# A graph kernel's first edge layer: one more tile of sender rows by one-hot matmul, scaled rows written once

## What was changed

In every fourth round (b == 0) six tiles are gathered instead of seven: tile `EXTRA` = 3 of the first chunk is no longer fetched, and its place in the ring is cleared. Its sender rows come from a second look-up (`look_more`), with a key load, one-hots (`hot_more`) and a selection (`select_more`) of its own. The second copy of the scaled rows, `t`, is gone; `turn` reads `gx` instead. As each half of a pair of chunks now lies in its own rows of `gx`, one transpose of 128 columns becomes two ordinary matmuls of 64 columns with the identity.

```diff
+EXTRA = TILES - 1
+def gathered(b):
+    return PER - 1 if b == 0 else PER
...
     for j in range(PER):
+        if n % QUAD == 0 and j == EXTRA:
+            continue
         pool.indirect_dma_start(
...
+                v.memset(gr[:, :, :, :].rearrange("p (m b) j d -> p m b j d", b=QUAD)[:, :, 0, ring_place(EXTRA), :], 0.0).then_inc(lo_step, 1)
...
-        t = many(QUAD, "t", [P, TILES, 2, D])
+        more_key, more_hot = sb("more_key", [P, P], F16), sb("more_hot", [P, KEYS], BF16)
...
+                def more_keys(n):
+                    if n.back(QUAD).exists():
+                        sp.wait_ge(more_hot_ok, n.m)
+                    sp.dma_start(more_key[:, :], key_v[bass.ds(n.n, 1), EXTRA, :].broadcast_to([P, P])).then_inc(more_in, 16)
...
+                    if n.b == 1:
+                        more_keys(n.back(1))
...
                     wait(pe, x_ok, n)
+                    if n.b == 0:
+                        pe.wait_ge(more_ok, n.m + 1)
                     for c in range(2):
                         to = agg_ps[0:XROW + XG, WIN * c:WIN * c + WIN]
...
                     wait(pe, x_ok, n.back(1))
+                    if n.b == 1:
+                        pe.wait_ge(more_ok, n.m + 1)
                     for c in range(KEYS // P):
...
+                def look_more(n):
+                    pe.wait_ge(more_hot_ok, n.m + 1)
+                    wait(pe, x_ok, n)
+                    for c in range(KEYS // P):
+                        for k in range(3):
+                            ins = nc.tensor.matmul(x_ps[:, 0:TOPS * X_DIM], more_hot[:, P * c:P * c + P], x_parts[:, k, c, :],
+                                                   start=c == 0 and k == 0, stop=c == KEYS // P - 1 and k == 2)
+                    ins.then_inc(more_looked, 1)
...
                     for i in range(TILES):
-                        ins = nc.tensor.transpose(t_ps[:, P * i:P * i + P], t[n.b][:, i, :, :].rearrange("p c d -> p (c d)"),
-                                                  ident[:, :])
+                        for c in range(2):
+                            ins = nc.tensor.matmul(t_ps[D * c:D * c + D, P * i:P * i + P], gx[n.b][:, i, c, 0:D], ident[:, :],
+                                                   start=True, stop=True)
                     ins.then_inc(turned, 1)
...
                     encode(n.back(1))
+                    if n.b == QUAD - 1:
+                        look_more(n.back(QUAD - 1))
                     sums(n.back(4))
                     turn(n.back(4))
                     look(n.back(2))
...
-                    for to in (t[n.b][:, :, :, :], gx[n.b][:, :, :, 0:D]):
-                        ins = v.tensor_tensor(to.rearrange("p i c d -> p (i c) d"), y_ps[n.half][:, :].rearrange("p (k d) -> p k d", d=D),
-                                              rs[:, :].rearrange("p (k d) -> p k d", d=1).broadcast_to([P, 8, D]), ALU.mult)
-                    ins.then_inc(t_ok, 1)
+                    v.tensor_tensor(gx[n.b][:, :, :, 0:D].rearrange("p i c d -> p (i c) d"), y_ps[n.half][:, :].rearrange("p (k d) -> p k d", d=D),
+                                    rs[:, :].rearrange("p (k d) -> p k d", d=1).broadcast_to([P, 8, D]), ALU.mult).then_inc(t_ok, 1)
...
+                def hot_more(n):
+                    dve.wait_ge(more_in, n.m * 16 + 16)
+                    if n.back(QUAD).exists():
+                        dve.wait_ge(more_looked, n.m)
+                    for c in range(KEYS // P):
+                        ins = v.tensor_scalar(more_hot[:, P * c:P * c + P], more_key[:, :], part4[:, c:c + 1], None, ALU.is_equal)
+                    ins.then_inc(more_hot_ok, 1)
+
+                def select_more(n):
+                    dve.wait_ge(more_looked, n.m + 1)
+                    v.scalar_tensor_tensor(of_top[:, :, :], row_f[:, 0:TOPS].rearrange("p (h d) -> p h d", d=1).broadcast_to([P, TOPS, X_DIM]),
+                                           more_f[:, bass.ds(n.m, 1)], x_ps[:, 0:TOPS * X_DIM].rearrange("p (h d) -> p h d", d=X_DIM),
+                                           ALU.is_equal, ALU.mult).then_inc(more_of_top_ok, 1)
+                    dve.wait_ge(more_of_top_ok, n.m + 1)
+                    v.tensor_reduce(gx[n.b][:, EXTRA, 0, D:D + X_DIM], of_top[:, :, :].rearrange("p h d -> p d h"), AX_X,
+                                    ALU.add).then_inc(more_ok, 1)
...
                     hot(n.back(1))
+                    if n.b == 2:
+                        hot_more(n.back(2))
                     squares(n.back(2))
                     add_sums(n.back(4))
                     take(n.back(3))
+                    if n.b == QUAD - 1:
+                        select_more(n.back(QUAD - 1))
                     scaled(n.back(2))
```

More of the change, by code:

```diff
@@ L154, in gather_sender_x @@
     if n >= QUAD:
-        pool.wait_ge(g_in[n % QUAD], n // QUAD * (16 * PER))
+        pool.wait_ge(g_in[n % QUAD], n // QUAD * (16 * gathered(n % QUAD)))
     for j in range(PER):
+        if n % QUAD == 0 and j == EXTRA:
+            continue
         pool.indirect_dma_start(
@@ L1016, in scale @@
                     for b in range(QUAD):
-                        dve.wait_ge(g_in[b], (last + QUAD - 1 - b) // QUAD * (16 * PER))
+                        dve.wait_ge(g_in[b], (last + QUAD - 1 - b) // QUAD * (16 * gathered(b)))
                     rows = gr[:, first:last, :, :].rearrange("p r j c -> p (r j) c")
@@ L1022, in _ @@
                 dve.wait_ge(lists_ok, LIST_BLOCKS)
+                v.memset(gr[:, :, :, :].rearrange("p (m b) j d -> p m b j d", b=QUAD)[:, :, 0, ring_place(EXTRA), :], 0.0).then_inc(lo_step, 1)
                 v.tensor_scalar(lo_i[:, :], idx_all[:, 0:EARLY * 8], P - 1, None, ALU.bitwise_and).then_inc(lo_step, 1)
-                dve.wait_ge(lo_step, 1)
+                dve.wait_ge(lo_step, 2)
                 v.tensor_copy(lo_e[:, :], lo_i[:, :]).then_inc(lo_step, 1)
-                dve.wait_ge(lo_step, 2)
+                dve.wait_ge(lo_step, 3)
                 cuts = {EARLY - 13: (0, 0), EARLY - 12: (0, 1), EARLY - 9: (1, 0), EARLY - 8: (1, 1)}
@@ L1542, in first_layer @@
         top_i, top_f = buf["hd"][:, 0:MAX_ROUNDS].bitcast(I32), buf["hd"][:, 0:MAX_ROUNDS]
+        more_key, more_hot = sb("more_key", [P, P], F16), sb("more_hot", [P, KEYS], BF16)
+        more_f = sb("more_top", [P, MAX_ROUNDS // QUAD])
+        more_i = more_f[:, :].bitcast(I32)
         part4 = sb("part4", [P, KEYS // P])
@@ L1551, in first_layer @@
         hot_ok, looked, of_top_ok, x_ok = (sem(k) for k in ("hot_ok", "looked", "of_top_ok", "x_ok"))
+        more_in, more_hot_ok, more_looked, more_of_top_ok, more_ok = (
+            sem(k) for k in ("more_in", "more_hot_ok", "more_looked", "more_of_top_ok", "more_ok"))
         s_c, s_vm, s_diag, s_rows, prepared = (sem(k) for k in ("const_step", "vec_means", "diagonals", "vector_rows", "prepared"))
@@ L1703, in _ @@
                 encode(last.back(1))
+                look_more(last.back(QUAD - 1))
                 for k in (4, 3, 2, 1):
@@ L1812, in take @@
                         return
-                    landed(dve, g_in, n, 16 * PER)
+                    per = gathered(n.b)
+                    landed(dve, g_in, n, 16 * per)
                     held(dve, passed)
-                    v.tensor_copy(gx[n.b][:, :, :, D:D + X_DIM].rearrange("p i c d -> p (i c) d")[:, 0:PER, :],
-                                  gr[:, bass.ds((n.m & (RING // QUAD - 1)) * QUAD + n.b, 1), :, :].rearrange(
+                    v.tensor_copy(gx[n.b][:, :, :, D:D + X_DIM].rearrange("p i c d -> p (i c) d")[:, 0:per, :],
+                                  gr[:, bass.ds((n.m & (RING // QUAD - 1)) * QUAD + n.b, 1), 0:per, :].rearrange(
                                       "p a j d -> p (a j) d")).then_inc(take_ok, 1)
@@ L1937, in _ @@
                 step(v.tensor_copy(top_f, top_i))
+                step(v.tensor_scalar(more_i, idx_all[:, :].rearrange("p (q r) -> p q r", r=8 * QUAD)[:, :, EXTRA:EXTRA + 1].rearrange("p q j -> p (q j)"),
+                                     KEYS.bit_length() - 1, None, ALU.logical_shift_right))
+                step(v.tensor_copy(more_f[:, :], more_i))
                 step(v.memset(ones_d[:, :], 1.0))
@@ L1962, in _ @@
                     take(last.back(k + 1))
+                    if k == 2:
+                        select_more(last.back(QUAD - 1))
                     scaled(last.back(k))
```

## What the kernel has to compute

```python
h = jnp.maximum(_layernorm(x, axis=-1), 0.0)
x = x + _L0_gnn_ref(h, src, dst)      # first graph: agg.at[dst].add(x[src]), 16 columns per edge
h = jnp.maximum(_layernorm(x, axis=-1), 0.0)
x = x + _L1_gnn_ref(h, edge_attr_8, src, dst, ...)
# in _L1_gnn_ref, before its two message steps:
e = _ln(silu(edge_feat @ w0 + b0) @ w1 + b1, g, beta)     # 400,000 edges, 8 -> 64 -> 64
```

## Baseline

| what | value |
|---|---|
| time, median of 3 | 11509.13 us (11509.02 to 11510.28) |
| the profiled execution | 11507.93 us, span 11506.1 us |
| mean granted TensorE clock, whole span | 0.86 |
| busy, whole span | PE 8101.7, DVE 5889.7, ACT 5694.6, POOL 8554.2 us |
| 1000 to 1500 us | PE 500.00, DVE 472.27, ACT 422.06, POOL 378.07 us busy, clock 1.00 |
| 2500 to 3000 us | PE 417.88, DVE 344.23, ACT 301.94, POOL 377.93 us busy, clock 0.91 |
| look-up matmuls (L1653, 12 a round) in 500 to 750 us | 204 |
| the same in 2500 to 3000 us | 691 |
| last sums of the first layer (L1642) begin | 3567.50 us |
| `select` (L1832, L1836), mean | 622 and 829 ns |
| sums into `agg` (L1850), mean of one; copy of the gathered rows (L1815) | 275 ns; 270 ns |

### Profiler output for the unedited kernel

One profiled execution on the slowest core, in us unless ns is written; L12 is line 12 of the kernel. 1 busy time (PEld: TensorE's weight loads), 2 busy tenths in 40 slices (PEclk: granted clock), 3 DMA queues, 4 the chain that ended last, 5 costly groups with the idle time before them and its releaser, 6 DMA issues. The chain is left out here.

```text
span 11506.1 us, 199621 instructions
## 1 busy us (share of the span) xinstructions
PE 8101.7 (70%) x55867; PEld 6196.6 (54%) x55867; DVE 5889.7 (51%) x13476; ACT 5694.6 (49%) x8980; POOL 8554.2 (74%) x9018
## 2 busy tenths in 40 slices
PE   5789997888886666666666666656666666666666
PEld 4678886666664444444454455544444444444444
DVE  9989996666664444444444444433333333333333
ACT  0068885666664444444444444444444444444444
POOL 6767777777776777777777777767777777777776
PEclk8799999989997888888888888878888888888888
DMA  2323332222222333333334444332222223333332
GB/s 76 62 51 61 63 62 48 52 52 52 52 52 66 95 94 96 96 96 95 99 101 104 104 103 101 101 75 68 69 69 69 69 68 72 73 72 72 72 72 59
DMA packets 1363896, 866.30 MB, mean 75 GB/s; under 512 B 896223, under 2 KB 1049840, under 8 KB 1362557
## 3 DMA queue, kind: packets, MB, share of 16 engines
q1 hardware_dynamic: 960162, 583.07, 18.6%
q0 software_dynamic: 287776, 227.99, 12.2%
q10 hardware_dynamic: 115376, 49.25, 1.7%
HBM read 627.59 MB, written 247.78 MB: 76 GB/s over the span
## 5 line engine op out<-in xcount | busy, mean ns | idle before, releaser
L2058 POOL DMA_INDIRECT edge_blk_g<-sender_part,idx_all x6256 | 5904.3, 944 | 1996.7 <-issue 1906.1
L2112 PE MATMUL edge_blk_hps<-ident,edge_blk_g 128*128 128x128 f32 x6256 | 1221.8, 356 | 2717.5 <-DMA edge_blk_g<-sender_part,idx_all 2717.5
L157 POOL DMA_INDIRECT gather_ring<-sender_x,idx_all x2422 | 2290.1, 946 | 776.2 <-issue 773.5
L2112 PEld LDWEIGHTS edge_blk_hps<-ident,edge_blk_g 128*128 128x128 f32 x6256 | 1027.7, 249 | 3367.1 <-DMA edge_blk_g<-sender_part,idx_all 3365.9
L2200 DVE SCALAR_TENSOR_TENSOR agg<-edge_blk_aggps,vecs,agg 64x64 f32 x1564 | 442.8, 283 | 3240.9 <-PE edge_blk_aggps L2074 3070.8
L2128 ACT ACT_TABLE_LOAD x1564 | 2006.6, 1283 | 59.8 <-ACTq L1151 31.5
L2142 ACT ACTIVATE edge_blk_h<-edge_blk_hps,vecs 128x512 f32<-128x512 f32 x782 | 537.3, 687 | 2964.9 <-PE edge_blk_hps L2112 2959.2
L2095 PEld LDWEIGHTS edge_blk_yps<-w_edge_blk,edge_blk_h 128*128 128x128 f32 x6256 | 1136.6, 254 | 65.3
L2183 DVE TENSOR_REDUCE edge_blk_red<-edge_blk_sq 128x8 f32<-128x512 f32 x782 | 536.1, 686 | 1145.0 <-ACT edge_blk_sq L2134 1128.0
L2095 PE MATMUL edge_blk_yps<-w_edge_blk,edge_blk_h 128*128 128x128 f32 x6256 | 1093.2, 333 | 0.0
L1717 ACT ACT_TABLE_LOAD x782 | 1003.3, 1283 | 33.3 <-PEq L95 19.0
(11 more groups left out here) (282 smaller groups left out, 11861.3 us busy)
## 6 DMA issues: line engine op xcount, KB each, us to landing
edge_blk_e<-edge_state SPq DMA_DIRECT2D x782, 256.0 KB
edge_state<-fl_e SPq DMA_DIRECT2D x391, 256.0 KB
edge_blk_g<-sender_part,idx_all POOLq DMA_INDIRECT x6256
edge_blk_dlb<-local_dst SPq DMA_DIRECT2D x1564, 64.0 KB
edge_state<-edge_blk_new SPq DMA_DIRECT2D x391, 256.0 KB
gather_ring<-sender_x,idx_all POOLq DMA_INDIRECT x2422
edge_blk_win<-receiver_part SPq DMA_DIRECT2D x1564, 16.0 KB
fl_attr<-attr_slots SPq DMA_DIRECT2D x391, 32.0 KB
```

The costliest lines, as they stand in the source:

```text
L157: pool.indirect_dma_start(out=gr[:, n % RING, ring_place(j), :], out_offset=None, in_=table, in_offset=bass.IndirectOffsetOnAxis(ap=idx_al ...
L2058: pool.indirect_dma_start(out=g[n % QUAD][:, i, 64 * c:64 * c + 64], out_offset=None, in_=ps_d, in_offset=bass.IndirectOffsetOnAxis(ap=idx ...
L2112: ins = nc.tensor.matmul(h_ps[n.half][:, P * i:P * i + P], g[n.b][:, i, :], ident[:, :], start=False, stop=i == TILES - 1)
```

## Forecast, written ahead of the run

TensorE was taken to bind the whole first layer: 7.35 us a round, about 7.9 with node tiles, from round 17 at 755 us, ending near 3610 us, 45 us slower. That gave 11550 us, range 11430 to 11690.

## On the chip

Slower: a run takes 1.8% more time than it did.

The changed kernel takes 11719.34 us (median; 11714.27 to 11730.17), the kernel before 11508.53 us in the same comparisons: a ratio of 1.0185, with a 95% interval of 1.0174 to 1.0196. It is 211 us slower. The profiled execution is one of the longer ones, 11737.0 us with a span of 11735.2 us, 229 us more than the 11506.1 us before. In it the last sums of the first layer begin at 3784.04 us against 3567.50 us before, 216.5 us later.

What follows compares the result with a forecast made beforehand.

Steps and rivals of the forecast that it cites:

- The direction: Whole kernel: slower than before, chance 0.53; faster 0.31, within 0.2% 0.16.
- The gathers alone would end about 105 us sooner: First layer's gathers: a quarter gather less each round, so the gathers alone end about 105 us sooner.
- VectorE has 0.6 us less to do, and binds nowhere: VectorE in the first layer: the change takes 0.6 us off it, and it binds nowhere.
- TensorE binds the whole layer, so that the shorter gathers are not seen: First layer: TensorE binds throughout, and the lead of 53 rounds of gathers is never used up.
- The column halves of the turn's matmuls overlap in part, about 1.0 us a turn: Turn on TensorE: sixteen instructions of 55 to 77 ns, 1.0 us in all, 0.6 us more than four transposes.
- 6.95 us of instructions a round: TensorE's round without the wait: 5.85 us, plus 0.5 for the second look-up and 0.6 for the turn.
- The wait costs 0.4 us a round: TensorE before its next look-up: the second selection outlasts the turn by about 1.5 us, 0.4 us a round.
- 0.55 us a round for node tiles: TensorE's rounds with node tiles: about 7.9 us a round, against 7.35 without them.
- the forecast end of the layer, 3610 us: First layer: from round 17 at 755 us, 182 and then 192 rounds end near 3610 us, against 3567 before.
- halves that overlap fully: Turn's matmuls: full overlap with the selection hidden gives 7.0 us a round; layer 90 us sooner, 11420 us.
- halves that don't overlap at all: Turn's matmuls: if the column halves do not overlap at all, the kernel takes about 11720 us.
- A forecast of the second stage: Changed kernel with four transposes: layer ends about 200 us sooner than with the change, 11525 us, range 11490 to 11560.

## Looking back

### Why the prediction was wrong

The main cause of the measured loss is a wait that the change puts into TensorE's list in every fourth round, while its added work has made TensorE the engine that binds the whole first layer. TensorE can't begin its next look-up until VectorE has done the second selection, and VectorE does that only after adding sums for which it had itself waited. The wait is 1.87 us each time. With nothing but the selection moved ahead of those sums the kernel took 11499.79 us instead of 11719.34: 220 us, the whole loss. The added work alone, 1.2 us a round, uses up nearly all that the fewer gathers give: the kernel took those 11499.79 us with all of the work and no wait, 11405.81 us when the turn was four transposes again as well, and 11508.53 us before the change.

The direction was forecast; two terms of the sum were too small, the instructions of a round and, above all, the wait. Point by point:

- *The gathers alone would end about 105 us sooner.* Right. The last one is issued at 3461.5 us instead of 3561.0, and with the turn cheap and the wait gone the kernel took 11405.81 us, 102 us less than before.
- *VectorE has 0.6 us less to do, and binds nowhere.* Wrong, though no term of the sum hung on it. The second copy of the scaled rows, 0.69 us, is gone, but the second one-hots and the second selection take about 0.55 us a round: from 1000 to 1500 us VectorE was busy for 5.68 us a round instead of 5.57. And through the order of its list it makes the wait.
- *TensorE binds the whole layer, so that the shorter gathers are not seen.* Right. VectorE waits for gathered data for 2.8 us in the whole layer, where it had waited for 439.8, and GpSimd has nothing left to issue from 3500 to 3750 us.
- *The column halves of the turn's matmuls overlap in part, about 1.0 us a turn.* The size was right, 1.03 us from start to start, but by luck. The sixteen instructions start in pairs, a pair every 0.11 us, which is the time of one transpose of as many moving columns: two overlap fully, and the eight pairs need 0.87 us. The other 0.15 us are gaps behind the first pair and ahead of the look-up. The Trainium skill, TensorEngine Tiling (Array Packing), Key Properties, says that different tiles can execute weight loads and matmuls in parallel; this trace agrees, with two instructions started in each 0.11 us.
- *6.95 us of instructions a round.* A step that failed: it was 7.12 by the kernel with the selection moved ahead, 0.17 us too few, in 374 rounds 64 us. Of this, 0.10 us lie ahead of the turn: the sums take 1.43 us from start to start when 64-column matmuls follow, and 1.33 when transposes follow, in the kernel before and in the changed kernel with its transposes put back. The same section of the Trainium skill says that a change of tiling mode drains the engine; the gaps on both sides of the turn would fit, and no run isolates their cause. Another 0.06 us lie in the base: it was taken as 5.85 us from a count over 250 us, but two look-ups of the kernel before start 5.91 us apart (1301.25 and 1307.16 us).
- *The wait costs 0.4 us a round.* The step that failed most. The order was read rightly from the code, and the wait foreseen as about 1.5 us; it was 1.87 us, and it also costs clock, which was not counted at all. Per round the change loses 0.57 us to it: 0.47 as empty time (1.87 over four rounds) and 0.10 at half clock. From 1000 to 1500 us 4 of the 16 look-ups behind the wait took 3.8 to 3.9 us instead of 2.19. That is 0.17 us too few, in 374 rounds 64 us.
- *0.55 us a round for node tiles.* It was 0.69 us in the kernel without the wait (7.81 us a round from 2500 to 3000 us less the 7.12 from 1000 to 1500), in 192 rounds 27 us. And the change had done 14 rounds by 750 us, where the forecast kept the 17 of before (168 look-up matmuls in 500 to 750 us instead of 204): 3 rounds of 7.7 us, less the 5 us by which the forecast began later, 18 us.

The four terms make 173 us, and the forecast end of the layer, 3610 us, lies 174 us ahead of the measured 3784 us. None was large alone; all went the same way. The two side cases of the prediction don't follow from its own terms: halves that overlap fully, at 55 ns an instruction, make 6.8 us a round without the wait, not 7.0; and halves that don't overlap at all, sixteen instructions of 110 ns, make about 11760 us, not 11720. That the time came out at 11719 us is chance: the matmuls do overlap.

A forecast of the second stage missed too. With the turn's transposes put back the changed kernel was expected at 11525 us and took 11662.85: in one body of four the shorter turn goes straight into the wait, which grows from 1.87 to 2.56 us, and the granted clock falls from 0.99 to 0.96.

### What to carry to other kernels

Before work is moved from an engine that binds to one that has slack, add it up in each stretch: here TensorE had slack only late, and bound early, where a lead of 53 rounds of gathers had been built up. Added work makes that lead last longer, and costs nothing as long as it is still used up before the layer ends: with the dearer turn alone the kernel took 11509.79 us against 11508.08 before. When two engines hand one PSUM bank to and fro, place the consumer right after its own input in the other engine's list, not behind an operation that waits for later work: here that is worth 220 us of 11719 for two lines moved. And an engine that binds pays for a wait twice where the wait also lowers its clock.

### What the runs showed of the hardware

From 1000 to 1500 us TensorE's granted clock was 0.99 in the changed kernel, with a wait of 1.8 us in every 30 us, 0.96 with the turn's four transposes put back, where the wait is 2.4 us, and 1.00 with the selection moved ahead and no wait. It is one of two levels at any time, 2.4 or 1.2 GHz. At times the look-up right after the shorter wait ran at the lower one, as here in the kernel after, where the twelve matmuls took 3.87 us instead of 2.19:

```profile
739.45 1.09 PE L1698 MATMUL fl_tps<-ident,fl_gx 128*64 128x128 f32 x16
742.35 3.87 PE L1678 MATMUL fl_xps<-sender_x_parts,n_was 128*128 128x400 bf16 x12 [1.81 <-DVE fl_gx L1893]
746.06 0.27 PE L1649 MATMUL fl_atps<-ident,fl_attr 128*64 128x128 f32 x1
```

At 1326.69 us the same wait was followed by a look-up at full speed, so that the wait's length alone doesn't decide it; nor did it behind the longer wait, where the look-up at 1336.92 us took 2.19 us and the one at 1306.71 us 2.98. The Trainium skill, TensorE: Matmul & The Clock Gate, Part 1, says that the gate follows how busy TensorE has recently been, and gives two states; the trace agrees, with 1.00 from 1000 to 1500 us in the kernel whose TensorE is never idle there. The same page, Part 4, says that transposes don't count as busy in the way that matmuls do. The kernel with clock 0.96 has transposes ahead of its wait and the one with 0.99 has matmuls, so it stays open how much of 0.99 against 0.96 is the longer wait and how much the kind of instruction before it; the kernel with transposes and no such wait kept 1.00 from 1000 to 1500 us.

A transpose of 128 float32 columns is one instruction and 110 ns from start to start. The same by two ordinary matmuls of 64 columns is four instructions. In the records of the kernel after they start in pairs, 7 ns apart within a pair and 109 ns from pair to pair, so that four take 218 ns. Where such a group of sixteen stood between 96-column matmuls and 128-column look-ups, the steps into it, behind its first pair and out of it were 178, 153 and 205 ns, where the four transposes in the kernel before had 85, about 110 and 109 ns.
